# Token shift of a four-stage block: shifted tokens scaled from the PSUM bank, with new orders on every engine

## The edit

`b_before` replaces `b_xs`: ScalarE reads the bank of transposed tokens four times and writes them, moved by one token and scaled by 1-mu_k or 1-mu_r (table `rest`), into `before[0]` and `before[1]`. `b_shift` then takes the token itself from the bank, times mu, plus `before`. The subtractions for the low parts of xk, xr and the c keys move from GpSimd to VectorE. The orders of all engines and the bank table are laid out anew; `b_recept`'s high pass moves from the start of a step to the end of the step ahead, the rotation of the next group's keys from the end of a step to the start of the next one.

```diff
 BANK_ITEMS = {
-    "bank0": [["recept", 1], ["v", 0], ["gate", 0], ["rough3", 1], ["c_k", 0], ["c_score1", 1], ["a_out", 0],
-        ["c_score7", 1]],
...
+    "bank0": [["mix", 1], ["a_score6", 0], ["hidden1", 2], ["max_T", 1], ["hidden4", 2], ["c_score5", 1], ["x1_T", 0],
+        ["k", -1]],
...
# ScalarE
-            def b_xs(u):
+            def b_before(u):
+
                 bank = r.bank("x1_T")
                 act.wait_ge(*r.full(u, "x1_T"))
-                act.activation(xs[:, :, :, 1:P + 1].rearrange("p c s t -> p (c s) t"),
-                                          bank[:].rearrange("p (a t) -> p a t", t=P), ACT.Copy).then_inc(r.drained("x1_T"), 1)
+                for m in range(2):
+                    for c in range(NC):
+                        ins = act.activation(before[m][:, c, :, 1:P], bank[:, c * 256:(c + 1) * 256].rearrange("p (s t) -> p s t", s=GS)[:, :, 0:P - 1],
+                                             ACT.Copy, scale=rest[:, NC * m + c:NC * m + c + 1])
+                ins.then_inc(S["b_before"].sem, 1)
# VectorE
             def b_shift(u):
 
-                dve.wait_ge(*r.read(u, "x1_T"))
-                now = xs[:, :, :, 1:P + 1].rearrange("p c s t -> p (c s) t")
-                before = xs[:, :, :, 0:P].rearrange("p c s t -> p (c s) t")
-                dve.tensor_tensor(rows(AB.t1[:]), now, before, ALU.subtract).then_inc(S["b_d"].sem, 1)
-                dve.wait_ge(*S["b_d"].after(u))
-                for dst, mu, sig in ((AB.qk[:, 0, :], "mu_k", "b_xk"), (AB.t2[:], "mu_r", "b_xr")):
+                bank = r.bank("x1_T")
+                dve.wait_ge(*S["b_before"].after(u))
+                for m, (dst, mu) in enumerate(((AB.qk[:, 0, :], "mu_k"), (AB.t2[:], "mu_r"))):
                     for c in range(NC):
-                        dve.scalar_tensor_tensor(rows(dst)[:, GS * c:GS * c + GS, :], rows(AB.t1[:])[:, GS * c:GS * c + GS, :],
-                                                 cols[:, COL[mu] + c:COL[mu] + c + 1], xs[:, c, :, 0:P],
-                                                 ALU.mult, ALU.add).then_inc(S[sig].sem, 1)
+                        ins = dve.scalar_tensor_tensor(dst[:, c * 256:(c + 1) * 256], bank[:, c * 256:(c + 1) * 256],
+                                                       cols[:, COL[mu] + c:COL[mu] + c + 1], flat(before[m][:, c]), ALU.mult, ALU.add)
+                        if m == 0:
+                            ins.then_inc(S["b_xk"].sem, 1)
+                ins.then_inc(r.drained("x1_T"), 1)
+
+            def b_xk_lo(u):
+                dve.wait_ge(*S["b_xk_hi"].after(u))
+                dve.tensor_tensor(flat(CD.k_lo), AB.qk[:, 0, :], raw(flat(CD.k_hi)), ALU.subtract).then_inc(S["b_xk_lo"].sem, 1)
...
# TensorE, end of a step (as it is after the change, from x_T(n) on)
+ x_T(n); d_down(i, 4); d_down_lo(i, 4); d_down(i, 5); d_down_lo(i, 5); c_v(u); x1_T(u); a_q(n); a_q_lo(n)
+ c_v_lo(u); c_attend(j, 1); c_o_T(j, 0); b_key(u); c_o_T(j, 1); b_key_lo(u); a_k(n); a_k_lo(n)
+ c_y_T(j); a_q_T(n); b_recept(u)          # the next step begins with c_out(i), c_out_lo(i), b_recept_lo(j)
# VectorE, from the shift on
+ b_shift(u); b_xk_lo(u); a_rotate(n, 0); c_y(j, 0); b_xr_lo(u); c_y(j, 1)
+ # next step: c_values(j); b_k2(j); a_rotate(u, 1); low(i, "c_y_T", ...); a_qv_low(u) ...
# GpSimd, end of a step
+ ctx_lo(n); c_xb(j); a_rotated(n, 0)      # the next step begins with a_rotated(u, 1)
```

More of the change, by code:

```diff
@@ L54 @@
 BANK_ITEMS = {
-    "bank0": [["recept", 1], ["v", 0], ["gate", 0], ["rough3", 1], ["c_k", 0], ["c_score1", 1], ["a_out", 0],
-        ["c_score7", 1]],
-    "bank1": [["a_score1", 0], ["hidden0", 2], ["rough0", 1], ["rough6", 1], ["c_score3", 1], ["c_score6", 1]],
-    "bank2": [["a_score2", 0], ["a_score5", 0], ["c_q", 1], ["rough5", 1], ["max_T", 1], ["hidden5", 2], ["q", -1],
-        ["q_T", -1]],
[L60 to L63, removed]
[3 rows of a table removed]
+    "bank0": [["mix", 1], ["a_score6", 0], ["hidden1", 2], ["max_T", 1], ["hidden4", 2], ["c_score5", 1], ["x1_T", 0],
+        ["k", -1]],
+    "bank1": [["k_T", 0], ["x3_T", 2], ["c_q", 1], ["rough5", 1], ["hidden5", 2], ["x_T", -1], ["c_o1", 1], ["c_o_T1", 1]],
+    "bank2": [["v", 0], ["gate", 0], ["c_x_T", 1], ["rough1", 1], ["rough7", 1], ["c_score1", 1], ["c_score4", 1],
+        ["key", 0]],
[5 rows of a table added]
+        ["q_T", -1]],
 }
@@ L230, in build @@
         x2 = sb("x2", [P, GS, D])
-        xs = sb("xs", [P, NC, GS, P + 1])
+        before = [sb(f"before{m}", [P, NC, GS, P]) for m in range(2)]
+        rest = sb("rest", [P, 2 * NC])
         ssq = sb("ssq", [P, GS, H])
@@ L278, in build @@
         v_zero = sem("v_zero")
-        NDVE_CONST, NACT_CONST = 8, 3
+        NDVE_CONST, NACT_CONST = 9, 5
         def flat(x):
@@ L348, in body @@
                     load_ctx(n)
+                    mask(n)
                 if i is not None:
                     store(i)
-                if n is not None:
-                    mask(n)
             def mask_set():
@@ L917, in body @@
                 if i is not None:
+                    d_hidden(i, 2)
                     d_hidden_lo(i, 2)
+                    d_hidden(i, 3)
                 if u is not None:
@@ L921, in body @@
                 if i is not None:
+                    d_hidden_lo(i, 3)
                     d_down(i, 0)
@@ L925, in body @@
                 if i is not None:
-                    d_hidden(i, 3)
-                    d_hidden_lo(i, 3)
                     d_down_lo(i, 0)
-                    d_hidden(i, 4)
+                    d_hidden(i, 5)
                 if j is not None:
@@ L932, in body @@
                 if i is not None:
-                    d_hidden_lo(i, 4)
+                    d_down(i, 1)
                 if j is not None:
@@ L937, in body @@
                 if i is not None:
-                    d_down(i, 1)
                     d_down_lo(i, 1)
-                    d_hidden(i, 5)
+                    d_hidden(i, 4)
+                    d_hidden_lo(i, 4)
+                    d_down(i, 2)
                 if u is not None:
@@ L944, in body @@
                     d_hidden_lo(i, 5)
-                    d_down(i, 2)
                     d_down_lo(i, 2)
+                    d_down(i, 3)
                 if u is not None:
@@ L949, in body @@
                     a_out_lo(u)
+                if i is not None:
+                    d_down_lo(i, 3)
                 if j is not None:
@@ L955, in body @@
                     x_T(n)
-                if j is not None:
-                    c_o_T(j, 0)
                 if i is not None:
-                    d_down(i, 3)
-                    d_down_lo(i, 3)
+                    d_down(i, 4)
+                    d_down_lo(i, 4)
+                    d_down(i, 5)
+                    d_down_lo(i, 5)
                 if u is not None:
                     c_v(u)
-                if i is not None:
-                    d_down(i, 4)
-                if u is not None:
                     x1_T(u)
[L967 to L972, removed]
                 if n is not None:
@@ L975, in body @@
                     a_q_lo(n)
-                if i is not None:
-                    d_down(i, 5)
-                    d_down_lo(i, 5)
+                if u is not None:
+                    c_v_lo(u)
+                if j is not None:
+                    c_attend(j, 1)
+                    c_o_T(j, 0)
+                if u is not None:
+                    b_key(u)
+                if j is not None:
+                    c_o_T(j, 1)
+                if u is not None:
+                    b_key_lo(u)
                 if n is not None:
                     a_k(n)
-                if j is not None:
-                    c_o_T(j, 1)
-                if n is not None:
                     a_k_lo(n)
-                if u is not None:
-                    b_key(u)
-                    b_key_lo(u)
                 if j is not None:
@@ L991, in body @@
                     a_q_T(n)
+                if u is not None:
+                    b_recept(u)
             pe.wait_ge(ident_in, 16)
@@ L1079, in y_hi @@
                 act.activation(flat(ch.y[:, 0]), bank[:], ACT.Copy).then_inc(S[n + "_y_hi"].sem, 1)
-            def b_xs(u):
+            def b_before(u):
                 bank = r.bank("x1_T")
                 act.wait_ge(*r.full(u, "x1_T"))
-                act.activation(xs[:, :, :, 1:P + 1].rearrange("p c s t -> p (c s) t"),
-                                          bank[:].rearrange("p (a t) -> p a t", t=P), ACT.Copy).then_inc(r.drained("x1_T"), 1)
+                for m in range(2):
[3 more added lines that the diff above has]
+                ins.then_inc(S["b_before"].sem, 1)
             def b_xr_hi(u):
-                act.wait_ge(*S["b_xr"].after(u))
+                act.wait_ge(*r.read(u, "x1_T"))
                 act.activation(flat(CD.x_hi), AB.t2[:], ACT.Copy).then_inc(S["b_xr_hi"].sem, 1)
@@ L1195, in body @@
                     b_th(j)
```

(172 more changed lines are left out.)

39 lines of the change are left out of this document (4 added, 35 removed), and 8 rows, old and new, of the table BANK_ITEMS.

## The program it belongs to

```python
# stage b, on x after stage a and a layer norm
x_prev = concatenate([zeros((B, 1, C)), x[:, :-1, :]], axis=1)
xr = mu_r * x + (1.0 - mu_r) * x_prev
xk = mu_k * x + (1.0 - mu_k) * x_prev
r = sigmoid(einsum('btc,dc->btd', xr, W_r))
k = einsum('btc,dc->btd', xk, W_k)
k_act = square(relu(k))
out = r * einsum('btc,dc->btd', k_act, W_v)
...
x = x + xattn0(layernorm(x), ctx, ctx)      # a
x = x + ffn0(layernorm(x))                  # b
x = x + xattn1(layernorm(x), ctx, ctx)      # c
x = x + ffn1(layernorm(x))                  # d
```

## Baseline

| what | value |
|---|---|
| median of 3 runs | 1572.52 us |
| profiled execution, its time and its span | 1574.02 us, 1572.2 us |
| TensorE busy | 1504.4 us, 96% |
| VectorE, GpSimd, ScalarE busy | 83%, 65%, 60% |
| one step in the middle (the second set of c scores at 750.78 us, again at 797.25 us) | 46.47 us |
| GpSimd low part of xk (L1785), xr (L1790), c keys (L1780) | 1463, 1349, 1293 ns each |
| ScalarE from a bank, 512 columns (L1084), 256 columns (L1152) | 0.60 us, 382 ns |

### Its profile

One profiled execution on the slowest core, in us unless ns is written; L12 is line 12 of the kernel. 1 busy time (PEld: TensorE's weight loads), 2 busy tenths in 40 slices (PEclk: granted clock), 3 DMA queues, 4 the chain that ended last, 5 costly groups with the idle time before them and its releaser, 6 DMA issues.

```text
span 1572.2 us, 51662 instructions
## 1 busy us (share of the span) xinstructions
PE 1504.4 (96%) x18050; PEld 1395.8 (89%) x18050; DVE 1307.8 (83%) x2713; ACT 944.4 (60%) x1811; POOL 1022.0 (65%) x1674
## 2 busy tenths in 40 slices
PE   5689999999999999999999999999999999999986
PEld 4669999999999999999999999999999999999976
DVE  5668898888898888889888889888888988888853
ACT  4356666566656566666656665656666665666552
POOL 4556676766676676667676667667666767666642
PEclk7789999999999999999999999999999999999998
DMA  6000000000000000000000000000000000000000
GB/s 218 1 15 16 20 20 20 19 8 20 13 20 20 20 7 20 13 20 20 20 19 8 20 13 20 20 20 7 20 13 20 20 20 20 7 20 13 8 8 15
DMA packets 29500, 33.19 MB, mean 21 GB/s; under 512 B 2272, under 2 KB 27168, under 8 KB 29344
## 3 DMA queue, kind: packets, MB, share of 16 engines
q1 hardware_dynamic: 29472, 32.81, 6.4%
HBM read 24.42 MB, written 8.39 MB: 21 GB/s over the span
## 4 chain that ended last, share of the span: by engine, by line
PE 74%; DVE 14%; issue 6%; ACT 3%; POOL 2%; DVEq 1%; DMA 1%; SPq 0%; POOLq 0%; ACTq 0%
PE bank L415 16%; PE bank L431 11%; PE bank L422 8%; PE bank L438 6%; PE bank L448 6%; PE bank L852 5%; PE bank L587 4%; PE bank L462 4%; DVE cd_p L1368 3%; PE bank L788 2%; DVE cd_p L1370 2%; PE bank L469 2%; PE bank L860 2%; PE bank L474 2%; DVE ab_t L1442 2%
## 5 line engine op out<-in xcount | busy, mean ns | idle before, releaser
L1775 POOL TENSOR_TENSOR h_lo<-cd_t,h_hi 128x256 fp32r<-128x256 f32 x192 | 172.7, 906 | 180.2 <-ACT h_hi L1159 180.2
L1475 DVE TENSOR_REDUCE mx<-bank 128x4 f32<-128x512 f32 x256 | 158.7, 682 | 41.7 <-PE bank L728 41.7
L1144 ACT ACTIVATE cd_p<-bank,kcols 128x512 f32<-128x512 f32 x256 | 185.3, 780 | 4.1 <-PE bank L770 2.0
L1404 DVE TENSOR_TENSOR ab_p<-bank,decay 128x512 f32<-128x512 f32 x256 | 161.5, 683 | 4.1 <-PE bank L587 2.0
L415 PE MATMUL bank<-cd_x_hi,d_gate_hi 128*128 128x256 f32 x384 | 106.6, 299 | 0.8 <-ACT cd_x_hi L1019 0.8
L852 PE MATMUL bank<-d_down_hi,h_hi 128*128 128x256 f32 x384 | 105.6, 297 | 0.0
L415 PE MATMUL bank<-cd_x_hi,d_up_hi 128*128 128x256 f32 x384 | 101.0, 283 | 0.0
L415 PE MATMUL bank<-cd_x_hi,d_up_lo 128*128 128x256 f32 x384 | 100.9, 284 | 0.0
L415 PE MATMUL bank<-cd_x_hi,d_gate_lo 128*128 128x256 f32 x384 | 100.7, 284 | 0.0
L852 PE MATMUL bank<-d_down_lo,h_hi 128*128 128x256 f32 x384 | 99.5, 281 | 0.0
L1507 DVE SCALAR_TENSOR_TENSOR cd_t<-cd_t,bank 128x256 f32<-128x256 f32 x192 | 79.8, 416 | 19.6 <-ACT cd_t L1152 15.5
(11 more groups left out here) (271 smaller groups left out, 5626.6 us busy)
## 6 DMA issues: line engine op xcount, KB each, us to landing
xin<-in_x SPq DMA_DIRECT2D x32, 256.0 KB, 2.7
cin<-in_ctx SPq DMA_DIRECT2D x32, 256.0 KB, 2.9
out_x<-cd_xb SPq DMA_DIRECT2D x32, 256.0 KB, 2.2
decay<-in_decay SPq DMA_DIRECT2D x1, 1024.0 KB, 7.1
d_gate_landed<-in_d_gate SPq DMA_DIRECT2D x1, 768.0 KB, 7.0
d_up_landed<-in_d_up SPq DMA_DIRECT2D x1, 768.0 KB, 8.6
d_down_landed<-in_d_down SPq DMA_DIRECT2D x1, 768.0 KB, 9.6
bias<-in_bias SPq DMA_DIRECT2D x1, 512.0 KB, 8.1
```

What stands on the lines that cost most here:

```text
L1144: act.activation(flat(CD.p[:, g]), bank[:], ACT.Exp, bias=kcols[:, s, 1:2], scale=kcols[:, s, 0:1]).then_inc(r.drained(f"c_score{4 * s + g ...
L1404: dve.tensor_tensor(AB.p[:, g].rearrange("k c a q -> k c (a q)"), bank[:].rearrange("k (c n) -> k c n", c=NC), decay[:].rearrange("k (c h) ...
L1475: dve.tensor_reduce(mx[:].rearrange("q (c g) s a -> q g s c a", g=4)[:, g, s], bank[:].rearrange("q (c a k) -> q c a k", c=NC, a=2), AX_X, ...
L1775: pool.tensor_tensor(h_lo[:, i % 2, :], CD.t1[:, half_], raw(h_hi[:, i % 2, :]), ALU.subtract).then_inc(S["d_h_lo"].sem, 1)
```

## Measured

Slower: a run takes 2.4% more time than it did.

The change makes the kernel slower: 1610.15 us (1609.98 to 1611.4) against 1572.41 us for the kernel before, timed beside it; ratio 1.0237, interval 1.0224 to 1.0250. That is 37.7 us. The profiled execution of after took 1610.31 us, with a span of 1608.5 us.

The account below looks back on a forecast made before the run. TensorE was taken to bound the kernel. Fewer small-product runs and hidden waits, against waits at the step's end, were to net about 0.2 us per step, 6 us: 1566 us, between 1545 and 1592.

Parts of the forecast that it names:

- TensorE as the bound: Whole kernel: TensorE bounds it, busy 46.69 of 47.00 us in a middle stretch; the change leaves its products as they are.
- Most of this VectorE time lies off the path: VectorE, with GpSimd and ScalarE: most of the moved work is off the path; TensorE's waiting less is what counts.
- 3.9 us out, 3.8 us in: VectorE per step: difference and four mixes removed, four bank mixes and three subtractions added, so its load is even.
- c_y_T and a_q_T wait a few tenths: TensorE at the step's end: these two transposes wait a few tenths of a us in the new order.
- Three subtractions were priced at 0.69 us each: VectorE: the three subtractions moved from GpSimd cost about 0.69 us each, the price of the difference.
- The wait at c_out's low pass: TensorE at c_out's low pass: it still waits for VectorE's low part; before, 0.35 us per step, 11 us over 32 steps.
- the slower side's way: VectorE's subtractions meet GpSimd's SBUF calls, take near 0.94 us, delay c_y and rotations: 0.6 us per step, 1592 us; slower 0.35.
- The price of the old mixes: VectorE's four old mixes from SBUF, counted as removed work: 2 x 0.66 + 2 x 0.94 us per step.
- forecast 0.42: VectorE's four new mixes from the bank: estimated at 0.42 us each, as the gate's products of the same shape.
- One run of small products fewer on TensorE, 0.2 us per step: TensorE: 14 runs of transposes and small tiles between full products per step, not 15; estimated 0.2 us per step, 6 us.
- the prediction's other hope: TensorE elsewhere in the step: waits under 0.2 us that the modelled ends hide may go.

## Looking back

### Why the prediction was wrong

The forecast was 1566 us, a small gain, with 1545 to 1592 as its range; the kernel takes 1610.15 us, 37.7 us more than before.

**The main cause.** The change puts the subtraction for xr's low part on VectorE, in a string of calls with no gap over 0.18 us that runs from the token shift to the low part for c_out, stage c's output product, and TensorE waits for two results of that string in every step: c_y, stage c's attention output, and this low part. With this one call put back on GpSimd, and all else of the change kept, the kernel takes 1576.66 us: 33.5 of the 37.7 us are gone, 1.05 us per step. On VectorE the call takes 1.22 us: 0.68 us of its own and 0.54 us because it meets a call of GpSimd. GpSimd's next call, the addition for the rotated queries that TensorE needs too, takes 1.72 us instead of 1.28. With the subtraction one place later on VectorE it took 0.68 us and the kernel 1590.11 us, 20.0 us less, while the addition still took 1.78 us; the other 13.5 us came only with the subtraction on GpSimd, where the addition takes 1.28 us. So most of the loss seems to go with the meeting, on both engines; no run takes away the meeting alone and leaves the call in its place. The other parts are small: the new arithmetic alone in the old orders gives 1567.5 us, 5.3 us faster than before, and undone in the new orders it gives 1603.31 us, 6.8 us less than with it.

**TensorE as the bound: right.** It was nearly always busy in the middle before and there was little to win; new waits on its path show nearly in full. Three waits grew by 1.41 us together, and the step by 1.20 us; times 32 that is 38.4 us.

**"Most of this VectorE time lies off the path": the step that failed.** VectorE's load was counted and found even (3.9 us out, 3.8 us in), and evenness was taken for harmlessness. VectorE is busy for four fifths of the time, but its two longest waits of a step, 2.6 us for the last down product and 1.5 us for ScalarE, lie ahead of the mixes. From there on it has no gap over 0.18 us for 9.3 us. Work taken out of the mixes and put back as subtractions sat inside the same string, ahead of two things that TensorE asks for. Nor was the exchange even: the difference and the old mixes kept VectorE busy for 119.7 us of the run, the new mixes and the three subtractions for 138.6 us. Its busy time still fell, from 1307.8 to 1293.3 us, because two calls of stage a that took 1192 and 1084 ns before take 702 and 693 ns in the new orders.

**"c_y_T and a_q_T wait a few tenths": the place right, the size wrong.** c_y_T, the transposes of stage c's attention output, waits 1.04 us in each step. a_q_T, those of the rotated queries, starts 0.47 us behind c_y_T, about as before (0.44), but only because its own wait, for GpSimd's addition, ends at nearly the same time: with the subtraction moved behind c_y, c_y_T came in time and a_q_T 1.47 us behind it. Three subtractions were priced at 0.69 us each; two cost that (689 and 682 ns), and xr's costs 1216 ns. The wait at c_out's low pass, forecast to stay, went from 0.35 to 0.42 us, and the first attention product of stage a (a_attend) comes 0.30 us later, which was not forecast.

**The stretch was named as the slower side's way, with half its size.** The prediction said that the subtractions could meet GpSimd's calls, and gave 0.6 us per step and 1592 us; the step grew by 1.20 us. The stretch on VectorE, 0.54 us, is near that figure. Left out were the stretch on GpSimd, 0.44 us on the addition for the rotated queries, and the call's place ahead of c_y. It should have been the likeliest case: the four GpSimd calls around the end of a step (context low part, c_xb, the additions for the rotations) run next to it in the written orders.

**How the two engines meet.** When VectorE's call started 0.60 us into GpSimd's c_xb (an addition of a bias), it took 1.25 us and ended 0.54 us after c_xb; when it was moved so that it started 0.03 us ahead of GpSimd's addition, it took 0.68 us and the addition took 1.78 instead of 1.28. The one that comes second waits for the first to end. A mix with one operand in the PSUM bank stayed at 0.48 us beside a GpSimd subtraction, which took 0.75 us (0.73 elsewhere in that run). The Trainium skill, page "SBUF — State Buffer", section "Who interferes with whom", says the same: the port pair that VectorE and GpSimd share is held exclusively, and a VectorE instruction with two SBUF inputs contends with a GpSimd instruction that reads SBUF. The trace agrees, with 1.25 us against 0.68 and 1.78 us against 1.28.

**The price of the old mixes was read from a mean.** Before, the mixes have means of 661 and 942 ns. Their spread (min/median/max ns) shows what the mean hides, and one pair beside a GpSimd call shows where it comes from:

```profile
L1442 DVE SCALAR_TENSOR_TENSOR ab_qk<-ab_t,cols,xs x64: 472/483/1419, 62.9 to 1500.7; 128x256 f32<-128x256 f32 x64
L1442 DVE SCALAR_TENSOR_TENSOR ab_t<-ab_t,cols,xs x64: 470/474/1518, 64.7 to 1501.5; 128x256 f32<-128x256 f32 x64
...
758.17 1.91 DVE L1442 SCALAR_TENSOR_TENSOR ab_t<-ab_t,cols,xs 128x256 f32<-128x256 f32 x2
758.20 1.59 POOL L1722 TENSOR_TENSOR c_lo<-cin,c_hi 128x512 fp32r<-128x512 f32 x1 [0.63 <-ACT c_hi L1014]
```

Undisturbed a mix from SBUF takes 0.48 us, and the new mix from the bank takes 0.48 us too (forecast 0.42). So the change's saving was the meeting with GpSimd and the difference, 0.69 us, not the mixes. In the new orders GpSimd is idle at that moment (5.05 us ahead of c_lo), so there only the difference is saved, and ScalarE's four calls hold VectorE up for longer: from x1_T, TensorE's transposes of the tokens, to the first mix it takes 2.23 us after, and 1.27 us to the difference with the old arithmetic. Net, the new arithmetic loses 0.22 us per step there (3.81 against 3.59 us from x1_T to the end of the mixes), 7 us by 32 steps and 6.8 us measured. In the old orders, where the old mixes do meet GpSimd, it wins 5.3 us.

**One run of small products fewer on TensorE, 0.2 us per step:** no run shows this term. The 0.19 us per step that come back stand where both orders have the same products: the first scores of stage a start 0.57 us behind the start of a_v's low pass instead of 0.76. That fits the prediction's other hope, that waits under 0.2 us hidden elsewhere in the step would go. How much the remaining order changes cost is bounded by the kernel with the call back on GpSimd: 3.9 us above before in all. In it a_q_T comes 0.99 us behind c_y_T instead of 0.44, for GpSimd's addition of the rotated queries; against that the 0.35 us at c_out's low pass and the 0.19 us at the scores of stage a are gone. Whether c_xb behind that addition would bring the 0.55 us back was not tried.

### What to carry to other kernels

Before moving a call between engines, look where in the receiving engine's string it stands and who waits behind it: one call of 1.2 us in a string that TensorE waits for cost 33.5 us over 32 steps, though that engine's total busy time fell. Price a VectorE call with two SBUF inputs by what GpSimd does at the same moment, and look at the median beside the mean: the stretch belongs to the meeting, not to the call. Look at both sides of it: with VectorE's stretch of 0.54 us gone, GpSimd's addition was still 0.50 us longer than alone, and TensorE's wait for it, hidden until then, came to the front. When all orders are laid out anew, time the new arithmetic in the old orders as well; here it was a gain of 5.3 us hidden in a loss of 37.7.

### What was not expected of the hardware

Which engine pays goes by which starts first, be it by little: a start 0.03 us ahead of GpSimd's call kept VectorE at 0.68 us, a start 0.60 us into one cost it 0.57 us. Reading one operand of a mix from the PSUM bank instead of SBUF saved nothing by itself (medians of 480 and 474 ns from the bank, 483 and 474 ns from SBUF); it only kept the call out of GpSimd's way. A call with a single SBUF input can wait too: the mask's call, from int32 to bf16, takes 0.28 us while GpSimd is idle, and with the new arithmetic in the old orders 0.86 us, ending 0.15 us behind the GpSimd addition in which it started.
